# An adaptive feed-forward layer on one core: half of the first product, then its feed-forward units, then the other half

## The chip, the cores and the metric

The kernel runs on one core of a Trainium2 chip. The metric is the device time of one execution in microseconds (us); the time before is the median of three runs.

## The reference

`x` has 8 batches of 256 tokens with 1024 features. Each batch has its own weight matrix, picked by an id; its product is permuted over the features, goes through 16 small feed-forward heads (64 to 256 to 64, with GELU between), is permuted back, and is added to `x`. All is in 32-bit floats.

```python
w = weight[adapter_ids]                         # (8, 1024, 1024)
y = jnp.einsum('bsi,boi->bso', x, w)            # first product
t = y.reshape(2048, 1024)[:, perm].reshape(2048, 16, 64)
t = jnp.einsum('bhd,hdm->bhm', t, up)           # (2048, 16, 256)
t = jax.nn.gelu(t, approximate=False)
t = jnp.einsum('bhm,hmd->bhd', t, down)
t = t.reshape(2048, 1024)[:, argsort(perm)]
return x + t.reshape(8, 256, 1024)
```

## The kernel before

The first product is cut into 32 units: unit g is a quarter of the outputs (256) of batch g // 4. Each operand is split into a high part (fp32r, a copy by ScalarE: `w_high`, `x_high`) and the rest (a subtraction by VectorE: `w_low`, `x_low`). TensorE makes `lora_high` (high weights against high and low `x`) and `lora_low` (low weights against high `x`), in pairs: high of g, high of g+1, low of g, low of g+1. VectorE sums the two halves (`y_sum`), and ScalarE's DMA queue parks the unit in device memory (`y_park`, `y_rows`). SP's queue loads weights (four buffers `w_raw`) and `x`, and also `up` (behind weight `UP_AFTER` = 12) and `down` (behind weight `DOWN_AFTER` = 15); `up` is split at units 16 and 17 (`UP_UNITS`), into `up_hi` and `up_lo`.

The feed-forward part has 32 units f, in four groups of eight. A group is a chunk: 512 tokens (two batches) and all 1024 features, so group j needs units 8j to 8j+7 of the first product. GpSimd (POOL) gathers the permuted rows of `y_rows` into `t_raw` (`gather_t`, 16 places) once the chunk's units are parked; ScalarE and VectorE split them (`t_high`, `t_low`). In a group TensorE makes eight `up_unit`s (two accumulators h each, h = 0 to 15, in four PSUM banks in turn), then eight `down_unit`s. ScalarE applies GELU to most accumulators; VectorE first copies h = 2, 5, 8, 11 out (`up_copy`), whose GELU comes later in place. Accumulator h waits until the bank of h - 4 is free (`up_banks_free`); the first four of a later group wait for the additions of the group before (`added`). VectorE adds `x` (`add_x`), whose rows POOL gathered (`gather_rows`, and `gather_late_rows` into `w_raw` once the weights are done), and POOL scatters the result (`scatter`).

All 32 units of the first product come first, then the four groups. The eight splits of group 0 are made beside units 16 to 30, one for each pair (`T_FROM` = 16, lines 410 and 520), and those of a later group inside the group before it. `hidden`, the GELU's output, lies over `x_pair`, `w_hi` and `w_lo` in SBUF (lines 106 to 110): the first product's operands are dead when it is written.

The orders are written out by hand, one program for each engine; each waits on semaphores only, in its own order. Lines that are spoken of: 215 weight loads, 270 `gather_t`, 288 `scatter`, 332 `w_high`, 349 `y_park`, 356 `t_high`, 361 and 366 GELU, 443 `w_low`, 452 `x_low`, 464 `t_low`, 472 `y_sum`, 477 `up_copy`, 486 `add_x`, 588 and 598 the first product, 626 to 632 `up_unit`, 650 `down_unit`.

Of the kernel before, what the change touches and what calls it, by code (L numbers as in the profile page):

```python
# [14 lines left out]
B, S, D = 8, 256, 1024  # L15
# [4 lines left out]
OT = OU // P  # L20
# [40 lines left out]
COPIED = (2, 5, 8, 11)  # L61
GELU_PLACE = {0: 0, 1: 1, 3: 2, 4: 3, 6: 4, 7: 5, 9: 6, 10: 7, 12: 8, 2: 9, 13: 10, 5: 11, 14: 12, 15: 13, 8: 14, 11: 15}

UP_UNITS = (16, 17)
UP_HEADS = FU // len(UP_UNITS)
UP_AFTER, DOWN_AFTER = 12, 15
UP_AT = 8

T_FROM = 16

LATE = NF // 2

# [1 line left out]
def build(nc, x_cols, x_rows, x_late, w, up, down, perm, ids, out_rows):  # L74
# [3 lines left out]
    with ctx:  # L78
# [108 lines left out]
        def down_place(f, n):  # L187
# [2 lines left out]
                return ps[0][:, 0, 0:S]  # L190
            return ps[f % GROUP // 2][:, f % 2, :][:, token_parts(f)[0]]

        def w_landed(g):

            return 16 * (g // WRAW + (g % WRAW > PAIR))
# [52 lines left out]
        @block.gpsimd  # L248
        def _(pool):
            pool.dma_start(idx[:, 0, :], perm).then_inc(perm_in, 16)  # L250
            pool.wait_ge(perm_in, 16)
            for chunk in range(1, CH):
                nc.gpsimd.tensor_scalar(idx[:, chunk, :], idx[:, 0, :], D * chunk, None, ALU.add).then_inc(idx_ready, 1)
            pool.wait_ge(idx_ready, CH - 1)

            def rows_of(f):
                return bass.IndirectOffsetOnAxis(ap=idx[:, f // FU, f % FU:f % FU + 1], axis=0)

            def gather_t(f):
                chunk = f // FU  # L260
                if f % FU == 0:

                    for s in range(YS):
                        pool.wait_ge(y_parked[s], 16 * (LU // YS) * (chunk + 1))
                if f == UP_AT:
                    pool.wait_ge(up_lo_done, len(UP_UNITS))
                if f >= TG:

                    pool.wait_ge(up_done, MT * (f - TG + 1))
                nc.gpsimd.indirect_dma_start(t_raw[:, f % TG, :], None, y_rows[0:D * (chunk + 1), :],  # L270
                                             rows_of(f)).then_inc(t_in[f % TG], 16)

            def gather_rows(f):
                if f >= XR:
                    pool.wait_ge(out_written[f % XR], 16 * (f // XR))
                nc.gpsimd.indirect_dma_start(row_place(f), None, x_rows, rows_of(f)).then_inc(rows_in[f % XR], 16)

            def gather_late_rows(b):

                g = NL - WRAW + b // 2  # L280
                pool.wait_ge(w_lo_done, 2 * (g - PAIR + 1))
                block_rows = bass.IndirectOffsetOnAxis(ap=idx[:, 0, b:b + 1], axis=0)
                nc.gpsimd.indirect_dma_start(late_rows[:, b, :], None, x_late, block_rows).then_inc(late_rows_in[b], 16)  # L283

            def scatter(f):
                pool.wait_ge(added, f + 1)
                written = out_written[f % XR] if f < LATE else late_out_written
                nc.gpsimd.indirect_dma_start(out_rows, rows_of(f), row_place(f), None).then_inc(written, 16)  # L288

            for f in range(FU):  # L290
                gather_t(f)
            for f in range(XR):
                gather_rows(f)
            for f in range(FU, TG):
                gather_t(f)
            for b in range(FU):
                gather_late_rows(b)
            for j in range(GROUPS):
                for f in range(TG + GROUP * j, TG + GROUP * (j + 1)):
                    if f < NF:  # L300
                        gather_t(f)
                for f in range(GROUP * j, GROUP * (j + 1)):
                    scatter(f)
                if j == 0:
                    for f in range(XR, LATE):
                        gather_rows(f)
            for s in range(XR):
                pool.wait_ge(out_written[s], 16 * ((LATE - 1 - s) // XR + 1))  # L308
            pool.wait_ge(late_out_written, 16 * (NF - LATE))

        @block.scalar
        def _(act):
# [10 lines left out]
            def w_high(g):  # L323
                act.wait_ge(w_in[g % WRAW], w_landed(g))
                if g < PAIR + WS:
                    act.wait_ge(lora_done, OT * (g - WS + 1))
                else:
                    act.wait_ge(w_hi_read, g - WS - PAIR + 1)
                    act.wait_ge(w_lo_done, 2 * (g - WS - PAIR + 1))
                for n in range(2):  # L330
                    k = slice(n * HALF, (n + 1) * HALF)
                    nc.scalar.activation(w_hi[:, g % WS, k, :], w_raw[:, g % WRAW, k, :], ACT.Copy).then_inc(w_hi_done, 1)  # L332

            def x_high(b):
                act.wait_ge(x_in, 16 * b)
                if b >= XS:
                    act.wait_ge(lora_done, OT * LPB * (b - XS + 1))
                nc.scalar.activation(x_hi[:, b % XS, :, :], x_raw[:, :, :], ACT.Copy).then_inc(x_hi_done, 1)  # L338

            def up_high(n):  # L340
# [54 lines left out]

            y_park(0)
            y_park(1)
            for g in range(PAIR, NL, 2):
                if g % LPB == 2 and g // LPB + 1 < B:
                    x_high(g // LPB + 1)  # L400
                if g + 2 < NL:
                    w_high(g + 2)
                    w_high(g + 3)
                y_park(g)
                if g + 1 < NL - 1:
                    y_park(g + 1)
                if g in UP_UNITS:
                    up_high(UP_UNITS.index(g))
                    up_high(UP_UNITS.index(g + 1))
                if T_FROM <= g < NL - 2:  # L410
                    t_high((g - T_FROM) // 2)
            t_high(GROUP - 1)

            for j in range(GROUPS):
                gelu(j, 0)
                if j == 0:
                    y_park(NL - 1)
                gelu(j, 1)
                gelu(j, 3)
                gelu(j, 4)  # L420
# [9 lines left out]
                gelu(j, 15)  # L430
                gelu_in_place(j, 8)
                gelu_in_place(j, 11)
                if j + 1 < GROUPS:
                    for f in range(GROUP * (j + 1), GROUP * (j + 2)):
                        t_high(f)

        @block.vector
        def _(dve):
            def w_low_half(g, n):
                k = slice(n * HALF, (n + 1) * HALF)  # L440
                dve.wait_ge(w_hi_done, 2 * (g - PAIR) + n + 1)
                dve.wait_ge(lora_done, OT * (g - WS + 1))
                nc.vector.tensor_tensor(w_lo[:, g % WS, k, :], w_raw[:, g % WRAW, k, :],  # L443
                                        w_hi[:, g % WS, k, :].bitcast(F32), ALU.subtract).then_inc(w_lo_done, 1)

# [62 lines left out]
                    first_w_low(g, n)  # L508
            w_low(PAIR)

            for g in range(NL):
                if g % LPB == 2 and g // LPB + 1 < B:
                    x_low(g // LPB + 1)
                y_sum(g)
                if 0 < g < NL - 2:
                    w_low(g + 2)
                if g - 1 in UP_UNITS and g in UP_UNITS:
                    up_low(UP_UNITS.index(g - 1))
                    up_low(UP_UNITS.index(g))
                if T_FROM <= g < NL - 2 and g % 2 == 1:  # L520
                    t_low((g - T_FROM) // 2)
                if g == NL - 2:
                    t_low(GROUP - 1)

            for j in range(GROUPS):
                for h in COPIED:
                    up_copy(j, h)
                first = GROUP * j
                if j + 1 == GROUPS:
                    for f in range(first, NF):  # L530
                        add_x(f)
                else:
                    add_x(first)
                    add_x(first + 1)
                    add_x(first + 2)
# [10 lines left out]
                    t_low(first + GROUP + 7)  # L546
                    add_x(first + 6)
                    add_x(first + 7)

        @block.tensor  # L550
        def _(pe):
# [23 lines left out]
            def lora_high(g):  # L575
# [2 lines left out]
                if g % LPB == 0:  # L578
                    pe.wait_ge(x_lo_done, b)

                if g >= BANKS:
                    pe.wait_ge(y_summed, OT * (g - BANKS + 1))
                for o in range(OT):
                    col = slice(o * P, (o + 1) * P)
# [19 lines left out]
                else:  # L604
                    pe.wait_ge(gelu_done, gelus_to(j, h))

            def up_unit(f):
                j, ts = f // GROUP, f % SS
                if f == 0:
                    pe.wait_ge(up_lo_done, len(UP_UNITS))  # L610
# [1 line left out]
                for m in range(MT):  # L612
                    col = slice(m * P, (m + 1) * P)
                    h = MT * (f % GROUP) + m
                    if h >= BANKS:
                        up_banks_free(j, h - BANKS)
                    elif j == 0:
                        pe.wait_ge(y_summed, OT * (NL - BANKS + h + 1))
                    else:

                        pe.wait_ge(added, GROUP * (j - 1) + 2 * (h + 1))
# [33 lines left out]
            for n in range(PIECES):  # L655
                for g in range(PAIR):
                    first_lora_piece(g, n)
            for g in range(PAIR, NL, 2):
                lora_high(g)
                lora_high(g + 1)  # L660
                lora_low(g)
                lora_low(g + 1)
            for j in range(GROUPS):
                for f in range(GROUP * j, GROUP * (j + 1)):
                    up_unit(f)
                for f in range(GROUP * j, GROUP * (j + 1)):
                    down_unit(f)


# [33 lines left out]
```

## Time and profile before

| | |
|---|---|
| median of three runs | 290.82 us (290.67 to 290.87) |
| the profiled execution | 291.11 us, its span 289.3 us |
| TensorE (PE) busy | 284.1 us, 98% |
| VectorE (DVE) | 196.4 us, 68% |
| ScalarE (ACT) | 161.7 us, 56% |
| GpSimd (POOL) | 103.3 us, 36% |
| moved by DMA | 77.88 MB, mean 269 GB/s |

The profile shows one execution. Busy time is the sum of an engine's instructions; matmuls overlap, and their ends are modelled. The chain that ended last is followed back from the last instruction to what released it. In a timeline each row has its start and its length in us from the span's start, the engine, the line, the operation, what it writes and reads, how many instructions are merged, and in brackets how long the engine was idle before it and what ended that.

### The profile page before, as it was taken

The page shows a single profiled execution, that of the slowest core. Times are in us where ns is not written, and L with a number is a line of the kernel's source. Part 1 is how long each engine was busy: PE and PEld are TensorE (multiplying, and loading weights), DVE is VectorE, ACT ScalarE, POOL GpSimd, SP SyncE. Part 2 cuts the span into 40 slices and gives each one's busy share as a digit, 9 for nine tenths or more (in the row PEclk, how much of TensorE's full clock was granted, in tenths as well). Part 3 has the DMA queues.
Part 4 walks back from the last instruction along what each step waited for, and adds up shares of the span by engine and source line. Part 5 has one row for each costly group of instructions (what it writes and reads, how often), then busy time and mean ns, then how long its engine had stood idle before and what let it go on. Part 6 is the DMA issues. An engine that isn't in the chain of part 4 may idle for free.

```text
span 289.3 us, 4401 instructions
## 1 busy us (share of the span) xinstructions
PE 284.1 (98%) x1694; PEld 217.1 (75%) x1694; DVE 196.4 (68%) x227; ACT 161.7 (56%) x179; POOL 103.3 (36%) x96
## 2 busy tenths in 40 slices
PE   8999999999999999999999999999999999999994
PEld 7888898898898898898998998983376358338531
DVE  3688767867857949969859858562954675395333
ACT  5657328227237247456355350299579939948920
POOL 2000000008774000984000245175677773362054
PEclk9999999999999999999999999999999999999999
DMA  6999989889999999799987495665357653132033
GB/s 202 354 419 416 377 316 356 309 342 333 410 421 402 418 412 385 287 339 409 413 314 255 151 306 180 233 199 168 145 166 209 206 185 145 64 121 109 2 145 145
DMA packets 23796, 77.88 MB, mean 269 GB/s; under 512 B 2784, under 2 KB 11360, under 8 KB 18912
## 3 DMA queue, kind: packets, MB, share of 16 engines
q1 hardware_dynamic: 7056, 43.39, 38.7%
q0 software_dynamic: 7584, 25.18, 24.9%
q10 hardware_dynamic: 9136, 9.05, 9.0%
q8 instruction: 13, 0.21, 0.3%
q14 instruction: 7, 0.06, 0.1%
HBM read 60.82 MB, written 16.78 MB: 268 GB/s over the span
## 4 chain that ended last, share of the span: by engine, by line
PE 96%; DMA 1%; POOL 1%; DVE 0%; issue 0%; ACTq 0%; ACT 0%; POOLq 0%; DVEq 0%
PE ps L588 38%; PE ps L598 20%; PE ps L650 19%; PE ps L626 5%; PE ps L629 5%; PE ps L632 5%; PE ps L564 3%; PE ps L569 1%; DMA x_raw<-x_cols 1%; POOL out_rows L288 1%; ACTq L370 0%; DVE x_pair L492 0%; DVE w_raw L486 0%; ACT x_pair L375 0%; POOLq L308 0%
## 5 line engine op out<-in xcount | busy, mean ns | idle before, releaser
L588 PE MATMUL ps<-x_pair,w_hi 128*128 128x512 f32 x480 | 111.7, 390 | 0.0
L588 PEld LDWEIGHTS ps<-x_pair,w_hi 128*128 128x128 f32 x480 | 89.2, 188 | 17.9
L332 ACT ACTIVATE w_hi<-w_raw 128x1024 fp32r<-128x1024 f32 x58 | 58.0, 1048 | 37.3 <-PE ps L588 22.5
L270 POOL DMA_INDIRECT t_raw<-y_rows,idx x32 | 41.0, 1281 | 99.6 <-DMA y_rows<-y_out 84.3
L443 DVE TENSOR_TENSOR w_lo<-w_raw,w_hi 128x1024 fp32r<-128x1024 f32 x60 | 70.6, 1218 | 0.8 <-PE ps L569 0.8
L472 DVE TENSOR_REDUCE y_out<-ps 128x256 f32<-128x512 f32 x64 | 42.4, 687 | 36.0 <-PE ps L598 35.8
L598 PEld LDWEIGHTS ps<-x_pair,w_lo 128*128 128x128 f32 x480 | 59.6, 192 | 1.2
L598 PE MATMUL ps<-x_pair,w_lo 128*128 128x256 f32 x480 | 59.9, 283 | 0.0
L361 ACT ACTIVATE hidden<-ps 128x1024 f32<-128x1024 f32 x48 | 46.9, 1024 | 18.1 <-PE ps L632 16.4
L650 PE MATMUL ps<-hidden,down_sb 128*64 128x512 f32 (+1 forms) x264 | 55.8, 581 | 0.0
L650 PEld LDWEIGHTS ps<-hidden,down_sb 128*64 128x64 f32 x264 | 18.6, 137 | 35.5 <-issue 29.4
L356 ACT ACTIVATE t_hi<-t_raw 128x512 fp32r<-128x512 f32 x32 | 17.9, 638 | 33.2 <-DVE y_out L472 33.2
L477 DVE COPY hidden<-ps 128x1024 f32<-128x1024 f32 x16 | 19.6, 1225 | 14.8 <-PE ps L632 14.8
L288 POOL DMA_INDIRECT out_rows<-w_raw,idx x16 | 16.4, 1024 | 28.7 <-DVE w_raw L486 28.4
L626 PE MATMUL ps<-t_hi,up_hi 64*128 64x512 f32 x128 | 25.4, 394 | 0.0
L629 PE MATMUL ps<-t_lo,up_hi 64*128 64x512 f32 x128 | 25.0, 387 | 0.0
L632 PE MATMUL ps<-t_hi,up_lo 64*128 64x512 f32 x128 | 24.9, 386 | 0.0
L283 POOL DMA_INDIRECT w_raw<-x_late,idx x8 | 9.3, 1164 | 38.1 <-DVE w_lo L443 36.9
L486 DVE TENSOR_TENSOR w_raw<-ps,w_raw 128x512 f32<-128x512 f32 (+1 forms) x17 | 11.2, 658 | 16.1 <-PE ps L650 16.1
L338 ACT ACTIVATE x_pair<-x_raw 128x2048 fp32r<-128x2048 f32 x7 | 13.4, 1912 | 15.0 <-DVE y_out L472 13.9
L464 DVE TENSOR_TENSOR t_lo<-t_raw,t_hi 128x512 fp32r<-128x512 f32 x32 | 21.0, 686 | 1.1 <-ACT t_hi L356 1.1
L288 POOL DMA_INDIRECT out_rows<-rows,idx x16 | 17.5, 1092 | 8.9 <-DVE rows L486 6.2
(29 smaller groups left out, 157.9 us busy)
## 6 DMA issues: line engine op xcount, KB each, us to landing
w_raw<-w SPq DMA_DIRECT2D x29, 1024.0 KB, 7.9
y_rows<-y_out ACTq DMA_DIRECT2D x32, 256.0 KB, 6.6
x_raw<-x_cols SPq DMA_DIRECT2D x7, 1024.0 KB, 8.4
w_raw<-w SPq DMA_DIRECT2D x4, 256.0 KB, 4.6
w_raw<-w SPq DMA_DIRECT2D x2, 512.0 KB, 7.8
t_raw<-up SPq DMA_DIRECT2D x1, 1024.0 KB, 7.2
down_sb<-down SPq DMA_DIRECT2D x1, 1024.0 KB, 12.9
w_raw<-w SPq DMA_DIRECT2D x2, 384.0 KB, 6.6
```

What stands on the lines that cost most here:

```text
L270: nc.gpsimd.indirect_dma_start(t_raw[:, f % TG, :], None, y_rows[0:D * (chunk + 1), :], rows_of(f)).then_inc(t_in[f % TG], 16)
L288: nc.gpsimd.indirect_dma_start(out_rows, rows_of(f), row_place(f), None).then_inc(written, 16)
L332: nc.scalar.activation(w_hi[:, g % WS, k, :], w_raw[:, g % WRAW, k, :], ACT.Copy).then_inc(w_hi_done, 1)
L361: nc.scalar.activation(place, up_banks(h)[:, :, :], ACT.Gelu).then_inc(gelu_done, 1)
L443: nc.vector.tensor_tensor(w_lo[:, g % WS, k, :], w_raw[:, g % WRAW, k, :], w_hi[:, g % WS, k, :].bitcast(F32), ALU.subtract).then_inc(w_lo ...
L472: nc.vector.tensor_reduce(y_out[:, g % YS, o, :], y_bank(g, o).rearrange("p c s -> p s c"), mybir.AxisListType.X, ALU.add).then_inc(y_summ ...
L588: last = nc.tensor.matmul(y_bank(g, o), w_hi[:, ws, k, col], x_pair[:, xs, k, :, :], start=(k == 0), stop=False)
L598: last = nc.tensor.matmul(y_bank(g, o)[:, 0, :], w_lo[:, ws, k, col], x_hi[:, xs, k, :], start=False, stop=(k == KT - 1))
L626: nc.tensor.matmul(acc[:, i, :], up_hi[own, f % FU, col], t_hi[own, ts, :], start=True, stop=False)
L629: nc.tensor.matmul(acc[:, i, :], up_hi[own, f % FU, col], t_lo[own, f % TG, :], start=False, stop=False)
L632: last = nc.tensor.matmul(acc[:, i, :], up_lo[own, f % FU, col], t_hi[own, ts, :], start=False, stop=True)
L650: last = nc.tensor.matmul(acc[h * DH:(h + 1) * DH, :], down_sb[:, 2 * (f % FU) + h, m, :], hidden[:, f % HS, m, h, tok], start=(m == 0), s ...
```

## The change

The work is cut into two stages. Stage 0 makes units 0 to 15 of the first product and then groups 0 and 1; stage 1 makes units 16 to 31 and then groups 2 and 3. `up` is loaded behind weight 5, `down` behind weight 8, and `up` is split at units 8 and 9. The splits of a stage's first group are made in its last two pairs of units: three behind the first of them, five behind the second. At the end of group 1, ScalarE and VectorE split the first `x` and the first two weights of stage 1; as `hidden` lies over these tiles, they wait for the down units that read it last (`downs_ahead`). The first four units of stage 1 wait for additions instead of sums, as their banks were last read by those. POOL's order is written out anew. No arithmetic changes.

```diff
-UP_UNITS = (16, 17)
+UP_UNITS = (8, 9)
-UP_AFTER, DOWN_AFTER = 12, 15
+UP_AFTER, DOWN_AFTER = 5, 8
-T_FROM = 16
+UNITS_OF = (range(0, 16), range(16, NL))
+GROUPS_OF = ((0, 1), (2, 3))
+RESUMED = [units[0] for units in UNITS_OF[1:]]
+X_HELD, W_HI_AT, W_LO_AT = 2, 4, 6
+T_EARLY = {4: range(0, 3), 2: range(3, GROUP)}
...
+        def early_t(g):
+            s = stage_of(g)
+            return [GROUP * GROUPS_OF[s][0] + i for i in T_EARLY.get(UNITS_OF[s][-1] + 1 - g, ())]
+        def downs_ahead(g, held):
+            return GROUP * GROUPS_OF[stage_of(g) - 1][-1] + held
... POOL
+            for f in range(0, FU):
+                gather_t(f)
+            for f in range(0, XR):
+                gather_rows(f)
+            for f in range(FU, 2 * FU):
+                gather_t(f)
+            for f in range(0, FU):
+                scatter(f)
+            for f in range(XR, LATE):
+                gather_rows(f)
+            for f in range(FU, 2 * FU):
+                scatter(f)
+            for f in range(2 * FU, 3 * FU):
+                gather_t(f)
+            for b in range(0, FU):
+                gather_late_rows(b)
+            for f in range(3 * FU, NF):
+                gather_t(f)
+            for f in range(LATE, NF):
+                scatter(f)
... ScalarE: w_high, x_high, and their order
+                if g in RESUMED or g - 1 in RESUMED:
+                    act.wait_ge(down_done, downs_ahead(g, W_HI_AT + g % WS + 1))
+                if b * LPB in RESUMED:
+                    act.wait_ge(down_done, downs_ahead(b * LPB, X_HELD))
+            def first_products(stage):
+                end = UNITS_OF[stage][-1] + 1
+                for g in range(UNITS_OF[stage][0] if stage else PAIR, end, 2):
+                    if g % LPB == 2 and g + 2 < end:
+                        x_high(g // LPB + 1)
+                    if g + 2 < end:
+                        w_high(g + 2)
+                        w_high(g + 3)
+                    y_park(g)
+                    if g + 1 < end - 1:
+                        y_park(g + 1)
+                    if g in UP_UNITS:
+                        up_high(UP_UNITS.index(g))
+                        up_high(UP_UNITS.index(g + 1))
+                    for f in early_t(g):
+                        t_high(f)
... behind the GELUs of a stage's last group
+                elif stage + 1 < STAGES:
+                    nxt = UNITS_OF[stage + 1][0]
+                    x_high(nxt // LPB)
+                    w_high(nxt)
+                    w_high(nxt + 1)
... VectorE
+                if g in RESUMED or g - 1 in RESUMED:
+                    dve.wait_ge(down_done, downs_ahead(g, W_LO_AT + g % WS + 1))
+                for g in UNITS_OF[stage]:
+                    if g % LPB == 2 and g + 2 < end:
+                        x_low(g // LPB + 1)
+                    y_sum(g)
+                    if g > 0 and g + 2 < end:
+                        w_low(g + 2)
...
+                    if g % 2 == 1:
+                        for f in early_t(g - 1):
+                            t_low(f)
... the additions of a stage's last group
+                    add_x(first + 3)
+                    x_low(nxt // LPB)
+                    add_x(first + 4)
+                    add_x(first + 5)
+                    add_x(first + 6)
+                    w_low(nxt)
+                    add_x(first + 7)
+                    w_low(nxt + 1)
... TensorE
+                if stage_of(g) > 0 and g in UNITS_OF[stage_of(g)][0:BANKS]:
+                    pe.wait_ge(added, downs_ahead(g, 2 * (g % BANKS + 1)))
+            for stage in range(STAGES):
+                for g in (UNITS_OF[stage] if stage else UNITS_OF[0][PAIR:])[::2]:
+                    lora_high(g)
+                    lora_high(g + 1)
+                    lora_low(g)
+                    lora_low(g + 1)
+                for j in GROUPS_OF[stage]:
+                    last_unit = UNITS_OF[stage][-1] if j == GROUPS_OF[stage][0] else None
+                    for f in range(GROUP * j, GROUP * (j + 1)):
+                        up_unit(f, last_unit)
+                    for f in range(GROUP * j, GROUP * (j + 1)):
+                        down_unit(f)
```

## Rows read from the trace of the kernel before

**Rows 1.** The page: busy time, and shares of the chain that ended last.

```profile
PE 284.1 (98%) x1694; PEld 217.1 (75%) x1694; DVE 196.4 (68%) x227; ACT 161.7 (56%) x179; POOL 103.3 (36%) x96
...
PE 96%; DMA 1%; POOL 1%; DVE 0%; issue 0%; ACTq 0%; ACT 0%; POOLq 0%; DVEq 0%
```

**Rows 2.** The chain in order of time: start, length, what.

```profile
174.29 7.28 PE ps L588 x32
181.57 3.83 PE ps L598 x32
185.40 0.43 PE ps L626 x2
...
186.29 0.23 PE ps L626 x2
...
196.53 13.88 PE ps L650 x64
```

**Rows 3.** Timeline, VectorE at the old handover.

```profile
185.32 0.69 DVE L464 TENSOR_TENSOR t_lo<-t_raw,t_hi 128x512 fp32r<-128x512 f32 x1 [1.11 <-ACT t_hi L356]
185.93 1.28 DVE L472 TENSOR_REDUCE y_out<-ps 128x256 f32<-128x512 f32 x2
187.71 1.23 DVE L477 COPY hidden<-ps 128x1024 f32<-128x1024 f32 x1 [0.50 <-PE ps L632]
```

**Rows 4.** Timeline inside group 0: splits of t in a row.

```profile
201.95 4.27 ACT L356 ACTIVATE t_hi<-t_raw 128x512 fp32r<-128x512 f32 x8
...
206.07 1.89 DVE L464 TENSOR_TENSOR t_lo<-t_raw,t_hi 128x512 fp32r<-128x512 f32 x3
```

**Rows 5.** Timeline, TensorE: third accumulator's last pair, first pairs of h = 5 and 6.

```profile
187.28 0.39 PE L632 MATMUL ps<-t_hi,up_lo 64*128 64x512 f32 x2
...
188.87 0.40 PE L626 MATMUL ps<-t_hi,up_hi 64*128 64x512 f32 x2
...
189.56 0.39 PE L626 MATMUL ps<-t_hi,up_hi 64*128 64x512 f32 x2
```

**Rows 6.** Timeline, ScalarE at the old handover.

```profile
184.66 0.63 ACT L356 ACTIVATE t_hi<-t_raw 128x512 fp32r<-128x512 f32 x1 [7.01 <-DVE y_out L472]
186.34 1.03 ACT L361 ACTIVATE hidden<-ps 128x1024 f32<-128x1024 f32 x1 [1.05 <-PE ps L632]
...
187.66 7.90 ACT L361 ACTIVATE hidden<-ps 128x1024 f32<-128x1024 f32 x8 [0.29 <-issue]
```

**Rows 7.** Timeline, ScalarE: both halves of the high split of weight 6.

```profile
33.56 2.01 ACT L332 ACTIVATE w_hi<-w_raw 128x1024 fp32r<-128x1024 f32 x2 [4.39 <-PE ps L588]
```

**Rows 8.** Timeline, VectorE: a low split of x, and of a weight.

```profile
90.11 2.29 DVE L452 TENSOR_TENSOR x_pair<-x_raw,x_pair 128x2048 fp32r<-128x2048 f32 x1 [0.18 <-ACT x_pair L338]
...
95.22 2.35 DVE L443 TENSOR_TENSOR w_lo<-w_raw,w_hi 128x1024 fp32r<-128x1024 f32 x2
```

**Rows 9.** Timeline, POOL: first and last of eight gathers of t.

```profile
187.78 0.95 POOL L270 DMA_INDIRECT t_raw<-y_rows,idx  x1 [6.29 <-PE ps L632]
...
196.80 0.94 POOL L270 DMA_INDIRECT t_raw<-y_rows,idx  x1 [0.41 <-PE ps L632]
```

**Rows 10.** DMA issues from 98 to 99 and 187 to 188: KB each, us to landing.

```profile
y_rows<-y_out ACTq DMA_DIRECT2D x1, 256.0 KB, 13.8
...
y_rows<-y_out ACTq DMA_DIRECT2D x1, 256.0 KB, 2.1
t_raw<-y_rows,idx POOLq DMA_INDIRECT x1, 3.3
```

**Rows 11.** The page, DMA issues: the load of `up`.

```profile
t_raw<-up SPq DMA_DIRECT2D x1, 1024.0 KB, 7.2
```

**Rows 12.** The page, DMA queues of SP, POOL and ScalarE: packets, MB, engines' share.

```profile
q1 hardware_dynamic: 7056, 43.39, 38.7%
q0 software_dynamic: 7584, 25.18, 24.9%
q10 hardware_dynamic: 9136, 9.05, 9.0%
```

## What the change does to the time, told before it was run

> **What bounds the kernel now.** I read the page's busy shares first, then the chain that ended last, then the order of work on each engine at the one point where the kernel goes over from the first product to the feed-forward part, and last the transfers there. TensorE is busy for 284.1 of 289.3 us, and 96% of the chain is its matmuls [rows 1]. The chain in order of time shows no hole between them: a pair of units of the first product is 7.28 us of high passes and 3.83 us of low passes, 11.11 together; the last low pass ends at 185.40, and the first up matmuls start there; a group is 11.13 us of up products (185.40 to 196.53) and 13.88 us of down products, 25.01 together [rows 2]. So the kernel is a string of matmuls, and every other engine and every queue is hidden behind it. That decides how the change is to be read: it removes no matmul and adds none, so it can give back only what lies outside the matmuls, 289.3 - 284.1 = 5.2 us at the two ends, which it doesn't touch. It can lose wherever a handover leaves the string open. There was one handover between the parts, from product to feed-forward; now there are three: forward after unit 15, back after group 1, forward again after unit 31. And each has to be covered by half as many units.
>
> **Handover forward (twice): the sum of the forecast.** In the kernel before, the eight splits of group 0 (`t_high`, `t_low`) are spread over units 16 to 30, one for every two units. Now three come behind units 12 and 13 and five behind 14 and 15: `t_high(3..7)` on ScalarE behind the parking of unit 14, and `t_low(3..7)` on VectorE behind `y_sum(15)`. Ahead of the handover nothing is lost, as both engines wait there; what counts is what is queued behind these five. I take the old end (185.40) as the model and move the work in it.
> VectorE: the old row has one `t_low` at 185.32, then the two reductions of the last unit to 187.21, and the first bank copy `up_copy(0, 2)` waits for TensorE until 187.71 and takes 1.23 [rows 3]. Now the last reduction starts when the unit ends, 185.4, and takes 0.69, to 186.1; five `t_low` follow. Three in a row took 1.89, so 0.60 apart and five 3.09 [rows 4]; they end at 189.14 and the copy runs from about 189.06 to 190.29, 1.35 us later than before. TensorE needs this copy before the seventh accumulator (h = 6, which uses the bank of h = 2), and it began that one at 189.56 [rows 5]. The old slack, 189.56 - 188.94 = 0.62, is used up, and 190.29 - 189.56 = 0.73 is left over, 0.78 with the 0.04 or 0.05 that a release takes (the third accumulator's last pair ends at 187.67 [rows 5], the old copy starts at 187.71).
> ScalarE: the old `t_high` ran at 184.66, the first GELU at 186.34, the next ones from 187.66, 0.98 apart [rows 6]. Eight `t_high` in a row took 4.27, 0.52 apart, so five take 2.71 [rows 4] and end at 187.37; the first GELU goes from 186.34 to about 187.3 and the second ends near 189.3. TensorE needs the second before h = 5, which began at 188.87 [rows 5]: 0.46 late. This lies inside the 0.78, since both shift the same string of matmuls, so the larger counts and not the sum.
> A string that starts anew loses a little more: the first pair behind the old handover took 0.43 where later ones take 0.23 [rows 2], so up to 0.2. I take 0.9 us for one forward handover; the ends are 0.4 (ScalarE's lag alone) and 1.6 (VectorE's whole 1.35 with restart). Behind it the copies and GELUs catch up, because each has about half a microsecond of slack per bank, and nothing in the group can give TensorE the time back. Two handovers: 1.8 us (0.8 to 3.2).
>
> **Handover back (once).** `hidden` lies over `x_pair`, `w_hi` and `w_lo`, so the splits of units 16 and 17 wait for down products of group 1 (new waits on `down_done`). Behind ScalarE's waits nothing else is queued but the next product; behind VectorE's stand the additions that free the banks. Counted from the start of group 1: GELUs end at 16.55 (201.95 - 185.40) [rows 2, 4]; a down unit is 13.88 / 8 = 1.74. `x_high`, as long as the two halves of a `w_high` (an estimate by its size), may run at once and ends near 18.5; `w_high(16)` waits for the fifth down product, 19.8, and at 2.01 [rows 7] ends at 21.8; `w_high(17)` waits for the sixth, ends at 23.8. `x_low` (2.29 [rows 8]) starts behind `add_x(11)` at about 18.8 and ends at 21.1. TensorE wants these at 25.0: spare 3.2 and 3.9. `w_low(16)` (2.35 [rows 8]) runs from 24.0 to 26.4, wanted only behind both high passes at 32.3; `w_low(17)` ends at 29.4, wanted at 34.2. Banks are freed by additions in the same order, the last at 27, wanted by unit 19 at 39. So all is covered. The trace has no matmul of the first product behind one of the feed-forward part; its price is bounded by 0 and the 0.2 of the forward switch, and I take 0.1. If the cover failed (rival below) a bare `x_low` would cost 2.3.
>
> **The t gather of the second group of each stage.** Group 1 now follows its units by one group only. Its chain is `y_park(15)`, eight gathers on POOL, eight `t_high`, eight `t_low`. Gathers leave 1.29 us apart (187.78 to 196.80 [rows 9]), and one lands 3.3 us after its issue [rows 10]. If the parking lands in 2.1 us as it did at the old handover [rows 10], the gathers run from about 5.5 to 14.5 us behind the handover and the last lands at 18, where ScalarE's first `t_high` starts at 17.5: covered, and POOL's late-row gathers and scatters that are moved past them wait for other engines anyway. Price 0; a later landing is a rival.
>
> **Loads moved forward.** `up` goes behind weight 5 and `down` behind weight 8, a megabyte each, ahead of weights 6 and 9 on SP's queue. `up` landed 7.2 us after its issue [rows 11]. Weight 6 was split at 33.56, and ScalarE had then waited 4.39 us for TensorE, not for the load [rows 7]. A megabyte in front costs less than the 7.2; from below nothing. TensorE uses that split one pair later, at 185.40 - 13 x 11.11 = 41.0, so 7 us more cover lie behind: 0.
>
> **Sum.** 1.8 + 0.1 = 1.9 us. The profiled execution took 291.11, with 1.8 outside its span; it would become 293.0. The median of the runs is 290.82, 0.3 lower, so 292.7.
>
> **Rivals.**
> *No loss (not slower).* Place: the bank of h = 2 at the two forward handovers. The ends of matmuls are modelled, so what I call the moment at which TensorE needs the bank can be early; if it is 0.8 us later than the rows put it, copy and GELU both fit, and the time is 290.8 to 291.2. Against it: in the old group the copies start 0.04 us behind the modelled end, so the model can't be far off.
> *The parking of unit 15 lands late.* Around 98 us a parking took 13.8 us [rows 10], while row gathers and weights were queued. With that, it lands at 112.6, the gathers end at 122, the last lands near 126, its splits and the additions queued behind `t_low` on VectorE end near 128.5, while TensorE wants the fourth bank of group 1 at 96.5 (185.40 - 8 x 11.11, where unit 15 ends) + 25.0 + 0.9 + 2.1 = 124.5: 4 us more, 296.7 (295 to 300). It decides from a landing later than 108. Against it: in that stretch the loads of weights 20 to 23 and of the sixth batch are gone, and `up` and `down` came earlier, so some 5 megabytes fewer compete.
> The Trainium skill ("DMA: Bandwidth & Descriptors", section "Queues, rings and completion order") says that each DMA engine takes turns between the queues that have work, a packet from each. By this profile's packets (9.05 MB in 9136, against 43.39 in 7056 and 25.18 in 7584 [rows 12]), an estimate gives a parking queue beside two full ones 1.0 of 10.5 parts of the bytes, which would make the late landing the case as long as both stay full. The rows agree so far as 13.8 and 2.1 us differ [rows 10]; which of the two holds at the new handover no row shows.
> *The handover back opens.* If ScalarE or VectorE reaches `x_high` or `x_low` later than reckoned by the spare of 3 to 4 us, the load of units 16 and 17 is bare; 2 to 4 us more, 294.7 to 296.7. For it: five waits are new; against: each spare above.
> *Faster.* Only a shorter end could do it (the same last scatters behind the same last product), some tenths of a microsecond: 290.
>
> **Chances.** Forecast 0.75 (291.3 to 294.2), no loss 0.10, late parking 0.06, handover back 0.06, faster 0.03. Faster by over 0.2% (0.58 us, what a measurement can tell here): 0.03. Within: 0.13, the no-loss case and the lowest edge of the forecast. Slower: 0.84. The range 291.3 to 294.5 leaves out the faster case, most of the no-loss one, the late parking and the worse half of the handover back.
>
> **What would show it.** Right: behind units 15 and 31 VectorE runs five `t_low` in a row and the first bank copy starts 1.3 us later than the end of the unit allows; TensorE has a hole of 0.7 to 0.9 us in the fourth up unit, one in each stage, and none between group 1 and unit 16. Wrong: a hole at the start of group 1 or 3 with a wait on `t_lo` or on an addition (late parking), a wait of the high pass of unit 16 (handover back), or waits on weights 6 to 10 (the loads moved forward).

## The result, and the profile after

The median is 293.14 us (292.86 to 293.51, eight runs) beside 290.68 before (eight runs): a ratio of 1.0082, with an interval of 1.0071 to 1.0093. Slower by 2.46 us; forecast 292.7. The profiled execution took 293.2 us (before 291.11), its span 291.4 (before 289.3).

The page of the changed kernel, busy time and shares of the chain, answers to [rows 1]:

```profile
PE 285.7 (98%) x1694; PEld 217.5 (75%) x1694; DVE 196.3 (67%) x227; ACT 161.3 (55%) x179; POOL 104.1 (36%) x96
...
PE 92%; DVE 4%; DMA 1%; POOL 1%; issue 0%; ACTq 0%; ACT 0%; POOLq 0%; DVEq 0%
```

The busy shares hardly differ, so they don't show where the time went. The chain does: TensorE's part fell from 96% to 92%, and VectorE, at 0% before, has 4%. In order of time (start, length, what), the chain shows the three handovers, to be read beside [rows 2]:

```profile
92.57 3.84 PE ps L665 x32
96.44 0.69 DVE y_out L517
97.13 3.00 DVE t_lo L509 x5
100.14 1.15 DVE hidden L522
101.42 0.50 PE ps L693 x2
...
108.51 13.88 PE ps L717 x64
122.40 0.43 PE ps L693 x2
...
147.38 7.48 PE ps L655 x32
154.86 3.83 PE ps L665 x32
...
232.65 3.84 PE ps L665 x32
236.52 0.69 DVE y_out L517
237.21 3.01 DVE t_lo L509 x5
240.22 1.15 DVE hidden L522
241.50 0.50 PE ps L693 x2
...
248.59 13.88 PE ps L717 x64
...
285.86 0.70 DVE w_raw L531
```

The first product's last low pass ends at 96.41, and the down products of group 0 start at 108.51: 12.10 us for the up products where the old group took 11.13, a loss of 0.97. At the second forward handover (236.49 to 248.59) it is again 12.10. Between them the chain leaves TensorE and runs over the last sum, five `t_low`, and the first bank copy. On the way back, group 1 ends at 147.38 and the next high pass starts in the same hundredth, but takes 7.48 instead of 7.28. So 0.97 + 0.97 + 0.20 = 2.14 us. Measured whole, from the end of unit 15 to the addition behind the last full down unit: 285.86 - 96.41 = 189.45, before 283.77 - 96.50 = 187.27 (all four times are in the table below); the difference is 2.18. The start of an execution varies by some tenths, and this stretch leaves that out; the other kernels are compared by it too.

TensorE's own timeline at the first forward handover shows that the hole is three small ones (first pairs of the accumulators h = 3 to 7):

```profile
98.50 0.39 PE L693 MATMUL ps<-t_hi,up_hi 64*128 64x512 f32 x2
...
99.43 0.50 PE L693 MATMUL ps<-t_hi,up_hi 64*128 64x512 f32 x2
...
100.25 0.50 PE L693 MATMUL ps<-t_hi,up_hi 64*128 64x512 f32 x2
...
101.42 0.50 PE L693 MATMUL ps<-t_hi,up_hi 64*128 64x512 f32 x2 [0.20 <-DVE hidden L522]
...
102.19 0.42 PE L693 MATMUL ps<-t_hi,up_hi 64*128 64x512 f32 x2
```

Undisturbed accumulators are 0.68 or 0.69 apart [rows 5, from 188.87 to 189.56]. Here they are 0.93, 0.82, 1.17 and 0.77 apart: h = 4 is 0.25 late, h = 5 0.14 more, h = 6 0.49 more, and h = 7 another 0.09. VectorE and ScalarE at the same place:

```profile
96.44 0.69 DVE L517 TENSOR_REDUCE y_out<-ps 128x256 f32<-128x512 f32 x1 [0.20 <-PE ps L665]
97.05 3.09 DVE L509 TENSOR_TENSOR t_lo<-t_raw,t_hi 128x512 fp32r<-128x512 f32 x5
100.05 2.42 DVE L522 COPY hidden<-ps 128x1024 f32<-128x1024 f32 x2
```

```profile
95.66 2.19 ACT L387 ACTIVATE t_hi<-t_raw 128x512 fp32r<-128x512 f32 x4 [5.97 <-DVE y_out L517]
97.34 0.37 ACTq L380 DMA_DIRECT2D y_rows<-y_out  x1
97.76 0.62 ACT L387 ACTIVATE t_hi<-t_raw 128x512 fp32r<-128x512 f32 x1
98.28 3.74 ACT L392 ACTIVATE hidden<-ps 128x1024 f32<-128x1024 f32 x4
```

The copies run back to back from 100.05, 3.64 us behind the end of the unit; before, the first waited for TensorE and ran 2.31 behind it [rows 2, 3]. The first GELU starts at 98.28, 1.87 behind the end instead of 0.94 [rows 2, 6]. Both engines are late, and h = 4 and 5 wait for ScalarE, h = 6 for VectorE; two runs below part them.

### The profile page after: what moved, and what is told of

It reads as the page before. It is cut to its first block, busy times and chain, and to the rows that moved or that the text cites. A ratio compares the mean times of both kernels' runs of the same rounds, so it can differ in the third digit from the quotient of the medians.

```text
span 291.4 us, 4403 instructions
## 1 busy us (share of the span) xinstructions
PE 285.7 (98%) x1694; PEld 217.5 (75%) x1694; DVE 196.3 (67%) x227; ACT 161.3 (55%) x179; POOL 104.1 (36%) x96
## 4 chain that ended last, share of the span: by engine, by line
PE 92%; DVE 4%; DMA 1%; POOL 1%; issue 0%; ACTq 0%; ACT 0%; POOLq 0%; DVEq 0%
PE ps L655 38%; PE ps L665 20%; PE ps L717 18%; PE ps L693 4%; PE ps L696 4%; PE ps L699 4%; PE ps L628 3%; DVE t_lo L509 2%; PE ps L633 1%; DMA x_raw<-x_cols 1%; DVE hidden L522 1%; POOL out_rows L310 1%; DVE y_out L517 0%; ACTq L401 0%; DVE w_raw L531 0%
## 5 line engine op out<-in xcount | busy, mean ns | idle before, releaser
L292 POOL DMA_INDIRECT t_raw<-y_rows,idx x32 | 37.1, 1161 | 133.7 <-DMA y_rows<-y_out 75.8
L387 ACT ACTIVATE t_hi<-t_raw 128x512 fp32r<-128x512 f32 x32 | 17.3, 629 | 20.9 <-DVE y_out L517 20.9
L693 PE MATMUL ps<-t_hi,up_hi 64*128 64x512 f32 x128 | 26.3, 403 | 0.6 <-DVE hidden L522 0.4
L310 POOL DMA_INDIRECT out_rows<-rows,idx x16 | 19.9, 1241 | 10.4 <-DVE rows L531 7.4
L531 DVE TENSOR_TENSOR w_raw<-ps,w_raw 128x512 f32<-128x512 f32 (+1 forms) x17 | 11.2, 660 | 16.1 <-PE ps L717 16.1
L298 POOL DMA_INDIRECT rows<-x_rows,idx x16 | 19.6, 1228 | 4.9 <-issue 4.9
L509 DVE TENSOR_TENSOR t_lo<-t_raw,t_hi 128x512 fp32r<-128x512 f32 x32 | 20.3, 686 | 0.0
## 6 DMA issues: line engine op xcount, KB each, us to landing
t_raw<-up SPq DMA_DIRECT2D x1, 1024.0 KB, 11.2
```

The costliest lines, as they stand in the source:

```text
L693: nc.tensor.matmul(acc[:, i, :], up_hi[own, f % FU, col], t_hi[own, ts, :], start=True, stop=False)
```

## The experiments

Three theories stood against each other: the splits queued on VectorE (the forecast), those queued on ScalarE (S), and the handover itself, whatever is queued (H). Three more runs put a price on what the forecast had set at nothing, one on the switch. All times in the table are from the chain in order of time; "stretch" is the one of above.

```
kernel                       unit 15 ends  last addition  stretch  over before   median us  ratio (interval)
before                       96.50         283.77         187.27   -             -          -
changed                      96.41         285.86         189.45   2.18          293.14     1.0082 (1.0071 to 1.0093)
none in the last pair        96.25         283.70         187.45   0.18          291.01     1.0006 (0.9996 to 1.0015)
three in the last pair       96.65         284.10         187.45   0.18          291.37     1.0012 (0.9997 to 1.0026)
seven in the last pair       95.95         287.83         191.88   4.61          295.64     1.0169 (1.0148 to 1.0190)
ScalarE's splits early       96.26         285.75         189.49   2.22          293.15     1.0075 (1.0055 to 1.0095)
copies between the splits    96.16         284.79         188.63   1.36          292.18     1.0042 (1.0028 to 1.0056)
parking late                 96.30         291.16         194.86   7.59          298.50     1.0263 (1.0240 to 1.0285)
before, loads early          96.13         283.42         187.29   0.02          290.82     0.9998 (0.9988 to 1.0007)
three, and waits ahead       96.61         284.06         187.45   0.18          291.35     1.0011 (1.0001 to 1.0021)
```

**How many splits stand ahead of the copy.** Only the table of early splits is changed:

```diff
-T_EARLY = {4: range(0, 3), 2: range(3, GROUP)}
+T_EARLY = {6: range(0, 3), 4: range(3, GROUP)}    # none in the last pair
+T_EARLY = {4: range(0, 5), 2: range(5, GROUP)}    # three
+T_EARLY = {4: range(0, 1), 2: range(1, GROUP)}    # seven
```

> Changed kernel, but the eight splits of a stage's first group are made three behind the third pair from the end and five behind the last but one, so none stands between the last sum and the first bank copy. Theory (the forward handover loses 0.97 us each time because five t_low stand ahead of the first copy in VectorE's order): both losses go, 293.1 - 1.9 = 291.2 us. Rival S (ScalarE's five t_high delay the GELUs): also 291.2. Rival H (going over from product to feed-forward after only 16 units costs this by itself): 293.1.

> Five splits behind the last pair but one, three behind the last. Theory: the copy can start 0.65 + 3 x 0.60 = 2.4 us behind the end of the unit, when TensorE gives it its work at 2.3, so nothing is lost: 291.2 us. Rival S: three t_high end 0.9 us behind the end of the unit, as the first accumulator does: 291.2. Rival H: 293.1.

> One split behind the last pair but one, seven behind the last. Theory: two more t_low of 0.60 us ahead of the copy, at two handovers: 293.1 + 2.4 = 295.5 us. Rival S: two more t_high of 0.52 us, 295.2. Rival H: 293.1.

Measured 291.01, 291.37 and 295.64 us. With none or three the chain has no piece of VectorE at a forward handover, and both strings of up products are back to 11.10; the 0.18 that is left is about the 0.20 of the switch back. With seven the loss is (4.61 - 0.18) / 2 = 2.2 us at each handover, against 1.0 with five: two more splits of 0.60 each. So H falls: going over after 16 units costs nothing by itself. The dose fits a threshold, as the forecast had it: three fit into VectorE's slack, five don't. With three, the copy starts 2.44 us behind the end of the unit (96.65), 0.13 later than in the old order and within the slack of 0.62:

```profile
97.29 1.89 DVE L509 TENSOR_TENSOR t_lo<-t_raw,t_hi 128x512 fp32r<-128x512 f32 x3
99.09 1.22 DVE L522 COPY hidden<-ps 128x1024 f32<-128x1024 f32 x1
```

S would give much the same numbers, so these runs don't part the two. The chain with seven, at the first handover:

```profile
95.98 0.69 DVE y_out L517
96.67 4.21 DVE t_lo L509 x7
100.89 1.14 DVE hidden L522
102.17 0.50 PE ps L693 x2
```

**Which of the two queues.** First ScalarE's five splits are moved away and VectorE's order is kept; then ScalarE's order is kept and VectorE's copies are put between its splits.

```diff
-                    for f in early_t(g):
-                        t_high(f)
+                    if end - g == 4:
+                        first = GROUP * GROUPS_OF[stage][0]
+                        for f in range(first, first + GROUP):
+                            t_high(f)
```

> ScalarE makes all eight t_high behind the last pair but one, so its queue is free at the handover; VectorE's order is the changed kernel's, with five t_low behind the last sum. Theory: VectorE's copy is what ends last, so nothing moves: 293.1 us (292.8 to 293.3). Rival S: 291.2. Rival H: 293.1.

```diff
                         for f in early_t(g - 1):
-                            t_low(f)
+                            if f % GROUP < 4:
+                                t_low(f)
...
                 for h in COPIED:
                     up_copy(j, h)
+                    if j == GROUPS_OF[stage][0] and h in (2, 5):
+                        t_low(first + h + 2 - h // 5)
+                        t_low(first + h + 3 - h // 5)
```

> ScalarE as in the changed kernel (five t_high behind unit 14 and 30). VectorE makes one t_low behind the last sum, then the first copy, two t_low, the second copy, two t_low, the other copies: the same work in another order. Theory: VectorE's loss goes, and ScalarE's smaller lag shows behind it: the fifth and sixth accumulators start 0.25 and 0.38 us late in the changed kernel, so some 0.4 to 0.5 us are left at each handover: 292.1 us (291.8 to 292.4). Rival S and rival H: 293.1.

Freeing ScalarE alone gives nothing (293.15, stretch 2.22 over before), as VectorE's copy still ends last. TensorE no longer stops at h = 4 and 5 there; it has one hole, at h = 6, and loses as much:

```profile
101.27 0.51 PE L695 MATMUL ps<-t_hi,up_hi 64*128 64x512 f32 x2 [0.71 <-DVE hidden L524]
```

Freeing VectorE alone gives 292.18: (1.36 - 0.18) / 2 = 0.59 us stay at each handover. The chain now goes over ScalarE there (second forward handover):

```profile
235.62 1.46 ACT t_hi L387 x3
237.18 0.62 ACT t_hi L387
237.80 0.92 ACT hidden L392
...
238.85 0.50 PE ps L697 x2
```

So both queues are late, VectorE's by 1.0 and ScalarE's by 0.6, and the smaller is hidden behind the larger. S as the cause of the whole falls; as the next bound it holds.

**The cover of the gathers.** The last unit's parking is moved behind the 14th GELU:

```diff
                 gelu(j, 0)
-                if j == GROUPS_OF[stage][0]:
-                    y_park(UNITS_OF[stage][-1])
...
                 gelu(j, 15)
+                if j == GROUPS_OF[stage][0]:
+                    y_park(UNITS_OF[stage][-1])
```

> Changed kernel, but the last unit of each stage is parked behind the 14th GELU of the stage's first group and not behind the first, some 12.7 us later (estimate from the changed kernel's rows: 97.3 to about 110). It measures how much cover the gathers of the second group have. Theory: 5.4 us to spare in stage 0 (last gather lands near 116.2, wanted by 121.6) and 8.0 in stage 1; a parking lands in 2.1 us instead of 5.5 in stage 0, so 9.3 - 5.4 + 12.7 - 8.0 = 8.6 us more: 301.7 us (299 to 304). Rival (the chain of parking, gathers and splits is already what group 1 waits for): 315. Rival (never on the path): 293.1.

298.50 us, less than expected, and the rows say why. ScalarE, POOL and TensorE in stage 0 of this kernel:

```profile
108.46 0.37 ACTq L380 DMA_DIRECT2D y_rows<-y_out  x1
109.18 1.06 ACT L397 ACTIVATE hidden<-hidden 128x1024 f32<-128x1024 f32 x1
110.13 1.94 ACT L392 ACTIVATE hidden<-ps 128x1024 f32<-128x1024 f32 x2
```

```profile
111.45 0.95 POOL L292 DMA_INDIRECT t_raw<-y_rows,idx  x1 [20.31 <-DMA y_rows<-y_out]
```

```profile
126.58 0.50 PE L693 MATMUL ps<-t_hi,up_hi 64*128 64x512 f32 x2 [2.03 <-DVE rows L531]
```

The parking went out at 108.46, not at about 110, before the last two GELUs ahead of it in the program had even begun (110.13). The first gather left at 111.45; in the changed kernel it left at 103.71 (row below). Counted from the end of unit 15 (96.30 and 96.41) that is 7.8 us later. The group pair of this stage (unit 15's end to the end of group 1) took 149.61 - 96.30 = 53.31 us instead of 147.38 - 96.41 = 50.97, 2.3 us more. So the spare was 5.5 us, where 5.4 was expected for stage 0. TensorE waits where the late-parking rival had put it: at the fourth accumulator of group 1, for an addition that stands behind the late `t_low`. In stage 1 the first gather was 11.64 us later behind the handover (254.29 - 238.72 against 240.42 - 236.49), and the stage's end 3.07 us (291.16 - 238.72 against 285.86 - 236.49): 8.6 us to spare, 8.0 expected. What was missed is mainly the distance by which the edit moves the parking (in stage 0 by 11.2 us, from 0.93 behind the end of the unit to 12.16, and not by 12.7), not the cover.

**The loads moved forward,** in the kernel before alone:

```diff
-UP_AFTER, DOWN_AFTER = 12, 15
+UP_AFTER, DOWN_AFTER = 5, 8
```

> Kernel before, with the loads of up and down moved forward as in the change (behind weights 5 and 8), nothing else. Theory: a price of 0, 290.7 us. Rival (two megabytes more among the first weights and batches make TensorE wait): a megabyte moves in about 2.5 us at the 400 GB/s of that stretch, so up to 293.

290.82 us, a ratio of 0.9998: the price is 0. The stretch (0.02 over before) hardly bears on it, as it begins behind unit 15 and the loads stand ahead of units 6 and 9; but ahead of it, too, the chain runs from 18.34 to 96.13 over TensorE alone, as it does in the kernel before from 18.67 to 96.50. In this run ScalarE did wait for a load (weight 6 at 33.38, where [rows 7] waited for TensorE), but TensorE never did; in the changed kernel the same split, at 33.47, waited for TensorE as before. This run:

```profile
33.38 2.01 ACT L332 ACTIVATE w_hi<-w_raw 128x1024 fp32r<-128x1024 f32 x2 [3.60 <-DMA w_raw<-w]
```

**The 0.2 us of a switch.** To the kernel with three splits, the waits of the first matmuls behind a switch are moved ahead, at the five switches to the up products or back to the first product:

```diff
...
+            def ahead_of_product(g):
+                pe.wait_ge(x_lo_done, g // LPB)
+                pe.wait_ge(added, downs_ahead(g, 2))
+                pe.wait_ge(w_hi_done, 2 * (g - PAIR) + 2)
...
+                        if f == GROUP * (j + 1) - 1:
+                            if j != GROUPS_OF[stage][-1]:
+                                ahead_of_up(f + 1, None)
+                            elif stage + 1 < STAGES:
+                                ahead_of_product(UNITS_OF[stage + 1][0])
                         down_unit(f)
...
```

> The kernel with three splits in the last pair; in addition TensorE makes the waits of the first matmuls behind each switch one unit earlier (behind the last low pass but one, and behind the last down unit but one), when they are long fulfilled. At each switch the first pair takes 0.2 us more than its followers (0.43 for 0.23, and 7.48 for 7.28 at the new switch back). If the waits that stand in front of the first weight load cost this: five switches, 291.2 - 1.0 = 290.2 us. If the switch itself does (another shape behind the last one): 291.2.

Nothing changes: 291.35, the same stretch to the hundredth, and each of the five switches keeps its 0.2. Its chain at the switch back and at a switch within a stage:

```profile
121.60 0.43 PE ps L696 x2
...
146.59 7.48 PE ps L657 x32
154.06 3.83 PE ps L667 x32
```

So the waits are not the cause. What also changes there is the matmul's tile, which the timeline writes before each shape: 128*128 in the first product, 64*128 in the up products, 128*64 in the down products. From up to down there is a price as well, of 0.14 us, which the chain of the changed kernel hides in its one piece of 64 matmuls. The down products go in pairs, and cut short behind the first and the third matmul the chain has

```profile
108.51 0.57 PE ps L717
...
108.51 1.00 PE ps L717 x3
```

so the first pair takes 0.57, the next one 0.43. The Trainium skill ("TensorEngine Tiling (Array Packing)", section "Tiling Modes", under "Key Properties") says that a change of the tiling mode, not merely of the tile, drains TensorE. The trace agrees at four kinds of switch: 0.2 us to up from the product and from down, and from down to the product, and 0.14 from up to down. That the drain is the cause was not tried by itself. The first pair of h = 4, 5 and 6 at the late handover takes as long in the timeline (0.50) as the first one behind a switch (0.50 at 96.33 and 122.33), and there TensorE merely stood still; so the long first pair shows that the string of matmuls stopped, not why.

## Why the prediction was right, and where its steps missed

The time (292.7 forecast, 293.14 measured), its sign and its main cause were as forecast, and the undone edits give the loss back.

**Handover forward, twice: held, a little undersized.** The copy was put 1.35 us later, counted on the old rows, which is 3.66 us behind the end of the unit; it came 3.64 behind. Each handover was set at 0.9 and cost 0.97. The release was the part that was too small: it was set at 0.05, and between the end of the copy (101.29) and the first pair of h = 6 (101.42) lie 0.13. With the 0.73 of the forecast and 0.11 for a first pair that takes 0.50 and not 0.39, that makes the 0.97. The picture of one hole in the fourth up unit was incomplete, as TensorE stops at h = 4 and 5 for ScalarE first. These stops add nothing to the loss: in the run with ScalarE's splits early they are gone, and the stretch is as long (2.22 for 2.18). ScalarE's lag alone was set at 0.46 (0.4 as the lower end) and measures 0.59.

**Handover back: held in its cover, mis-sized in its switch.** No wait opened. The splits of unit 16 and `x` ran as worked out (`x_low` from 141.24 to 143.52, TensorE there at 147.38: spare 3.9 us, as forecast). The term "I take 0.1" is the one that failed in size: it is 0.2, the same as of the old switches, and the bound's upper end.

**The t gather of the second group: price 0 held, one step of it failed.** I let the parking land in 2.1 us, as at the old handover. In the changed kernel the parking of unit 15 took 5.5 us, and the gathers left at 103.71, 7.3 us behind the handover instead of 5.5. That the gathers are late by 1.8 us, and not by the 3.4 of the landing, is luck: the parking also went out earlier than the forecast implied, 0.93 us behind the handover (97.34):

```profile
y_rows<-y_out ACTq DMA_DIRECT2D x1, 256.0 KB, 5.5
```

```profile
103.71 0.94 POOL L292 DMA_INDIRECT t_raw<-y_rows,idx  x1 [12.46 <-DMA y_rows<-y_out]
```

The landing is between the 2.1 and the 13.8 of [rows 10], nearer to the low one. The loads that went with the late one before are no longer queued: from 97 to 100 us the DMA engines still moved 340 GB/s, but from 100 to 103 only 29, where the kernel before moved 415. There were still 5.5 us of cover (the run with the parking late), so it cost nothing. The Trainium skill's rule of taking turns between queues ("DMA: Bandwidth & Descriptors", section "Queues, rings and completion order"), from which an estimate made the late landing the case as long as both other queues stay full, decides nothing here, since by these rates they didn't stay full.

**Loads moved forward: held,** at a ratio of 0.9998, though the cover was thinner than told: in the run that moves the loads alone, ScalarE's split of weight 6 did come to wait for its load. That cost nothing, so such a wait on ScalarE is by itself no sign of a price.

**The rivals.** "No loss" fell (2.18 in the stretch). The late parking didn't occur, but its mechanism is real: in the run with the parking late, TensorE waits at the very bank named, beyond 5.5 us. The handover back didn't open, and nothing got faster. The time lies 0.4 over the forecast; the stretch accounts for 0.3 of it (2.18 for 1.9), and the rest is within what separates executions of one kernel.

No version here beats the kernel before: with the splits out of the last pair the new order costs 0.18 us in the stretch, which the medians can't tell from none. As TensorE's matmuls are the same, an order of stages can gain only what lies at the two ends, and this one doesn't touch them.

## What to carry to other kernels

Where one engine is busy from end to end, a new order of its work can only keep or open holes: look at each handover, write down what stands ahead of the first instruction that frees a buffer on every other engine, and compare its length with the slack. Work that is spread one piece at a time over a long stretch costs nothing there, but the same work pushed into the last pair stands ahead of the handover; here three pieces of 0.6 us fitted and five didn't. Two engines that are late at one place hide behind each other, so freeing the one shows what the other costs, and it is worth freeing both.

## What the runs showed of the hardware that was not expected

The price of a switch from one matmul tile to another, 0.2 us at the first pair, is not a matter of the waits in front of it: it stayed at 0.43 for 0.23 and 7.48 for 7.28 with these waits made one unit earlier.

ScalarE's queue sent out a DMA ahead of activations that come earlier in the program and had not yet begun. In the run with the parking late it left at 108.46, while the 13th and 14th GELU, both ahead of it, ran from 110.13. In the changed kernel, too, the parking that follows the first GELU in the program left at 97.34 and that GELU began at 98.28. It did not leave as soon as its own wait was met: the sum that it stores had been ready for some 11 us in the run with the parking late (the last sum of unit 15 ends at 97.02). In both it left 0.04 or 0.05 us behind the last matmul of the accumulator that the GELU just ahead of it waits for:

```profile
107.96 0.45 PE L699 MATMUL ps<-t_hi,up_lo 64*128 64x512 f32 x2
```

```profile
96.91 0.39 PE L699 MATMUL ps<-t_hi,up_lo 64*128 64x512 f32 x2
```

The first is the run with the parking late (it ends at 108.41), the second the changed kernel (97.30). So in these two runs a parking "behind" an activation was held by what that activation waits for, and not by its length.
